# Two dense attentions: the order of a unit's last sums and the next unit's first scores, and the time at which the bank of totals is copied

## Chip, cores and metric

The kernel runs on one core of a Trainium2 chip. The metric is the device time of one execution in microseconds. The program is one launch for a batch of four images; its four layers run one after the other for each image, and a hardware loop goes over the images.

## The reference, cut to what matters

Each image has 128 channels and 64 x 64 = 4096 positions. Four layers follow each other:

- layer 0: a non-local block with one head of 64 features: `f = theta^T phi`, `a = softmax(f)`, `y = a g^T`, then a projection and a residual
- layer 1: a transformer block whose attention has 4 heads of 32 features over the 4096 positions: `scores = q^T k * scale`, `attn = softmax(scores)`, `out = attn v`, then the projection and an MLP
- layer 2: a wavelet block with a top-k attention on 1024 positions, a convolution branch and an MLP
- layer 3: a gated convolution block with a patch-wise Fourier filter

The two dense softmax attentions over 4096 x 4096 scores, in layers 0 and 1, are what the change touches.

## The kernel before, in words

Every engine has its own program, written out by hand, and the engines are joined by semaphores alone. An attention is cut into units: in layer 0 a unit is 1024 queries (4 units an image), in layer 1 it is 512 queries of a pair of heads (16 units an image, pair 0 and pair 1 of one chunk of queries in turn). A unit has two passes.

Pass A finds the maximum of every query's row. TensorE makes 64 tiles of 128 queries by 512 keys in PSUM banks 0 and 1 (`l1_tile`, L381; `l0_tiles`, L342 to L345). VectorE reduces each (`maxima`, L1131) and gives the bank back through `tile_free`; with two banks, a tile waits for the reduction of the tile two before it. After the 64th, VectorE negates and splits the maxima (L1137 to L1141), TensorE turns them into rows (L450), and VectorE copies the rows beside the queries (L1144), so that the scores of pass B come out with the maximum already subtracted.

Pass B runs in 32 steps of 128 keys. In step s TensorE makes the scores of step s + 1 (`l1_scores`, L389; `l0_scores`, L352 and L353) in banks 2 and 3 or 4 and 5 in turn, ScalarE takes the exponential of both banks in one instruction (`exp`, L797) into one of four buffers P, and TensorE multiplies the exponentials by the values and adds up in bank 6 (`over_keys`, L360). The totals of the softmax are added up in bank 7: GpSimd adds the P buffers (L1085 in layer 1, in pairs; L1061 in layer 0), and TensorE multiplies what comes of it by ones (also L360; in the trace these read ARENA and SM). In layer 1 the sums of two steps go together in the odd step. In step 31 there are four matmuls over the keys for bank 6 and four for bank 7, and the last of them raises `p_used`.

`unit` interleaves pass A of unit k + 1 with pass B of unit k in TensorE's program, by the fixed plan `TILE_PLAN`: two or three tiles, the scores of the next step and the sums of this one in each step, no tile after step 28. The first scores of unit k + 1 (`first_scores`) stand before the sums of step 31 in layer 0, and behind all of step 31 in layer 1. The first unit of an image has no pass B beside it and the last one no pass A.

Between two units the banks 6 and 7 are emptied. In layer 1 ScalarE, after exponential 0 of the new unit, waits for `p_used` and copies the lower half of both banks, one after the other (`l1_take`, L834), and then goes on with exponential 1. VectorE adds the upper halves to the copies (`l1_add`, L1157): that of bank 6 after the new pass A's second reduction, that of bank 7 after the sixth (`t in (1, 5)`). The first releases bank 6 (`o_free`), for which TensorE waits before the sums of step 1; the second releases bank 7 (`z_free`), for which it waits in step 6. In layer 0 ScalarE copies both banks whole (`l0_take`, L827) after exponential 0, when `p_used` and `sum_used` have come, and releases both with `o_free`. Later VectorE divides the sums by the totals (`divide`, L1168 and L1172).

These are the functions that the diff touches, and what calls them.

Of the kernel before, what the change touches and what calls it, by code (L numbers as in the profile page):

```python
# [14 lines left out]
CH = 512  # L15
# [70 lines left out]
def build(nc, x, weights, consts, out, nb=B):  # L86
    nc.disable_value_cache = True
    ctx = ExitStack()
    with ctx:
# [237 lines left out]
        def _(pe):  # L327
# [38 lines left out]
            def l0_sums(ub, s):  # L366
                pe.wait_ge(L0.p_ready, ub * STEPS + (s + 3))
                if s == 0:
                    pe.wait_ge(L0.o_free, ub + 1)
                last = over_keys(6, [GT[:, s, :]] * 2, halves(P[s % 4]), s == 0, s == STEPS - 1)  # L370
                if s == STEPS - 1:
                    last = over_keys(7, [ONES[:, 0:64]] * 2, halves(P[s % 4]), True, False)
                last.then_inc(L0.p_used, 1)
                if s == STEPS - 1:
                    pe.wait_ge(L0.p_summed, ub * L0_SUMS + (L0_SUMS + 3))
                    over_keys(7, [ONES[:, 0:64]] * 2, halves(PSUMS[0]), False, True).then_inc(L0.sum_used, 1)
# [17 lines left out]
            def l1_sums(pair):  # L394
# [3 lines left out]
                def sums(ub, s):  # L398
                    if s % 2 == 1:
# [5 lines left out]
                        last = over_keys(6, values(s - 1), two, j == 0, j == STEPS // 2 - 1)  # L405
                        if j >= L1_SUMS:
                            last = over_keys(7, [ONES[:, 0:32]] * 4, two, False, j == STEPS // 2 - 1)
# [10 lines left out]
            def unit(L, at, ua=None, a_tile=None, a_col=None, a_scores=None, ub=None, b_scores=None, b_col=None,  # L418
# [22 lines left out]
                for s in range(STEPS):  # L441
# [17 lines left out]
                    if ub is not None:  # L459
                        b_sums(ub, s)  # L460
                    tiles(max(planned - 2, 0))
                if L is L1 and ua is not None and ub is not None:
                    first_scores()
# [323 lines left out]
        def _(act):  # L787
# [3 lines left out]
            act.sem_inc(L0.o_free, 1)  # L791
            act.sem_inc(act_counted, 2)
# [7 lines left out]
            def l0_exps(u, take=None):  # L800
                for s in range(STEPS):
# [5 lines left out]
                    if s == 0 and take is not None:  # L807
                        take()

            def l1_exps(u, scale, take=None):  # L810
                for s in range(STEPS):
# [7 lines left out]
                    if s == 0 and take is not None:  # L819
                        take()  # L820

            def l0_take(u, c):
                act.wait_ge(L0.p_used, u * STEPS + (STEPS + 4))
                act.wait_ge(L0.sum_used, u + 2)
                act.sem_inc(wait_passed, 1)
                for bank, to in ((6, Y0), (7, Z0)):
                    last = go(to[:, bass.ds(c, 1), :].rearrange("p a n -> p (a n)"), PS[:, bank, :], ACT.Copy)  # L827
                last.then_inc(L0.o_free, 1)

            def l1_take(u, pair, col):  # L830
                act.wait_ge(L1.p_used, u * (STEPS // 2) + (STEPS // 2 + 2))
                act.sem_inc(wait_passed, 1)
                for bank, to in ((6, O1), (7, Z1)):
                    go(to[64 * pair:64 * pair + 64, bass.ds(col, CH)], PS[0:64, bank, :], ACT.Copy).then_inc(L1.taken, 1)  # L834

            act_at = [0]
            with act.Fori(0, nb) as b:
# [10 lines left out]
                with act.Fori(1, NCH // 2) as q:  # L848
                    l0_exps(u0 + q, lambda: l0_take(u0 + q - 1, q - 1))
                l0_take(u0 + (NCH // 2 - 1), NCH // 2 - 1)  # L850
# [38 lines left out]
                l1_exps(u1 + 1, scale, lambda: l1_take(u1, 0, 0))  # L889
                with act.Fori(1, NCH) as q:  # L890
                    l1_exps(u1 + q * 2, scale, lambda: l1_take(u1 + q * 2 - 1, 1, q * CH - CH))
                    l1_exps(u1 + q * 2 + 1, scale, lambda: l1_take(u1 + q * 2, 0, q * CH))
                l1_take(u1 + (2 * NCH - 1), 1, N - CH)
# [216 lines left out]
        def _(dve):  # L1110
# [702 lines left out]
```

## Time and profile before

| | us |
|---|---|
| median of 3 runs | 10383.24 (10381.53 to 10385.8) |
| the profiled execution's own time | 10380.15 |
| its span, first to last instruction | 10378.4 |
| TensorE busy (matmuls), VectorE, ScalarE, GpSimd | 7559.5 (73%), 6905.0 (67%), 4943.5 (48%), 3407.6 (33%) |
| mean granted TensorE clock, as a share of full speed | 0.854 |

Of the two windows that group 2 below shows, the first is layer 0's attention of image 0, the second layer 1's; the other three images look alike. Busy shares are averages over stages with different limits, so they say little by themselves.

All the times in the rows are microseconds from the start of the span. A timeline row is: start, length, engine, line, operation, output <- input, shape, count; in square brackets the idle time of the engine before it and what ended that. Rows that follow each other on an engine and have one line are merged into one, with their count.

### The profile page before, as it was taken

The numbers are of one execution on the slowest core, as the hardware profiler recorded it, in microseconds if no ns is written. First come the engines' busy times: TensorE is split into PE (matmuls) and PEld (weight loads), VectorE is DVE, ScalarE is ACT, GpSimd is POOL, SyncE is SP. The second block draws the span as 40 slices with busy tenths as digits, with TensorE's granted clock in tenths as the row PEclk, the third lists the DMA queues.
The fourth block names the chain that finished last, engine by engine and source line by source line (L and its number), as shares of the span: only waits on it lengthen the run. The fifth ranks groups of instructions, "written<-read, shape, count | busy, mean of one in ns | idle before, by whom it ended". The sixth has DMA issues, their size and how long they took to land.

```text
span 10378.4 us, 126106 instructions
## 1 busy us (share of the span) xinstructions
PE 7559.5 (73%) x34312; PEld 2213.1 (21%) x34312; DVE 6905.0 (67%) x11997; ACT 4943.5 (48%) x6300; POOL 3407.6 (33%) x1547
## 2 busy tenths in 40 slices
PE   8889995337888999533698899953369889995336
PEld 2222221003222222100322222210032222221003
DVE  5367775885536777588653677758855367775885
ACT  3335554662333555576233355547623335554762
POOL 5635551000463555100046355510005635551000
PEclk9989997668998999766899899976689989997668
DMA  0010000000001000000000000000000000000000
GB/s 24 1 25 1 1 1 0 1 1 8 9 1 25 1 1 1 0 1 1 9 9 3 22 1 1 1 0 1 1 11 6 6 19 1 1 1 0 1 1 9
DMA packets 20434, 53.01 MB, mean 5 GB/s; under 512 B 6305, under 2 KB 6305, under 8 KB 18593
## 3 DMA queue, kind: packets, MB, share of 16 engines
q1 hardware_dynamic: 10656, 33.21, 1.0%
q10 hardware_dynamic: 9216, 12.60, 0.5%
q8 instruction: 318, 5.21, 0.2%
q14 instruction: 244, 1.99, 0.1%
HBM read 12.23 MB, written 8.39 MB: 2 GB/s over the span
## 4 chain that ended last, share of the span: by engine, by line
PE 52%; DVE 18%; issue 15%; ACT 7%; POOL 3%; DVEq 2%; ACTq 2%; DMA 0%; POOLq 0%; SPq 0%; PEldq 0%
PE PS L360 18%; PE PS L381 9%; DVE SM L1131 6%; PE PS L389 6%; POOL ARENA L1061 3%; ACT ARENA L797 2%; PE PS L342 2%; ACT XIN L935 2%; PE PS L352 2%; PE PS L353 2%; DVE XIN L1398 1%; PE PS L772 1%; PE PS L343 1%; DVE ARENA L1405 1%; ACTq L874 1%
## 5 line engine op out<-in xcount | busy, mean ns | idle before, releaser
L1131 DVE TENSOR_REDUCE SM<-PS 128x1 f32<-128x512 f32 x5120 | 3294.3, 684 | 1452.6 <-PE PS L381 872.2
L797 ACT ACTIVATE ARENA<-PS 128x1024 f32<-128x1024 f32 x2560 | 2609.6, 1023 | 2941.3 <-PE PS L389 1819.2
L1085 POOL TENSOR_TENSOR ARENA<-ARENA 128x1024 f32<-128x1024 f32 x896 | 2112.3, 2358 | 2194.8 <-ACT ARENA L797 1734.1
L381 PE MATMUL PS<-ARENA 96*128 96x512 f16 x4096 | 1599.2, 401 | 237.4 <-DVE SM L1131 133.7
L360 PE MATMUL PS<-ARENA 128*32 128x512 f32 (+1 forms) x10240 | 1658.7, 613 | 148.2 <-ACT ARENA L797 138.6
L935 ACT ACTIVATE XIN<-ARENA 128x1024 f16<-128x1024 f32 x1056 | 1197.2, 1136 | 480.9 <-DVE ARENA L1410 404.2
L1061 POOL TENSOR_TENSOR ARENA<-ARENA 128x1024 f32<-128x1024 f32 x480 | 1129.1, 2352 | 832.0 <-ACT ARENA L797 809.2
L389 PE MATMUL PS<-ARENA 98*128 98x512 f16 x4096 | 1233.3, 383 | 9.2 <-ACT ARENA L797 4.9
L1096 POOL MEMSET ARENA<- 128x1156 f32 x12 | 12.3, 1064 | 2591.0 <-DVEq L287 2591.0
L381 PEld LDWEIGHTS PS<-ARENA 96*128 96x128 f16 x4096 | 376.3, 97 | 2054.8 <-DVE SM L1131 1894.2
L360 PE MATMUL PS<-ARENA,SM 128*32 128x512 f32 (+1 forms) x4736 | 647.1, 604 | 13.5 <-POOL ARENA L1061 13.5
L607 PE MATMUL PS<-ARENA,K 128*96 128x512 f32 x256 | 165.0, 807 | 647.5 <-DVE ARENA L1309 573.5
L1335 DVE TENSOR_SCALAR_CACHE_REDUCE ARENA<-ARENA 128x1024 f16<-128x1024 f32 x480 | 582.3, 1275 | 16.7 <-issue 16.7
L389 PEld LDWEIGHTS PS<-ARENA 98*128 98x128 f16 x4096 | 379.9, 99 | 379.5 <-issue 111.7
L634 PE MATMUL PS<-ARENA 98*128 98x512 f16 x512 | 210.1, 544 | 343.3 <-DVE ARENA L1315 204.2
L643 PE MATMUL PS<-ARENA 128*32 128x512 f32 x1024 | 204.6, 885 | 311.9 <-DVE ARENA L1315 309.3
L360 PEld LDWEIGHTS PS<-ARENA 128*32 128x32 f32 (+1 forms) x10240 | 263.9, 113 | 751.5 <-issue 380.3
L352 PE MATMUL PS<-ARENA 128*128 128x512 f16 x1024 | 397.8, 388 | 5.0 <-DVE ARENA L1144 5.0
L353 PE MATMUL PS<-ARENA 66*128 66x512 f16 x1024 | 393.8, 385 | 0.0
L342 PE MATMUL PS<-ARENA 128*128 128x512 f16 x1024 | 348.7, 394 | 52.7 <-DVE SM L1131 27.7
L1315 DVE SCALAR_TENSOR_TENSOR ARENA<-PS,ARENA 128x1024 f32<-128x1024 f32 x256 | 296.7, 1216 | 53.9 <-ACT ARENA L962 51.8
L1398 DVE SCALAR_TENSOR_TENSOR XIN<-ARENA 128x1024 f32<-128x1024 f32 x256 | 324.5, 1273 | 1.5
(266 smaller groups left out, 7604.5 us busy)
## 6 DMA issues: line engine op xcount, KB each, us to landing
ARENA<-XIN SPq DMA_DIRECT2D x192, 64.0 KB, 2.1
ARENA<-XIN ACTq DMA_DIRECT2D x192, 64.0 KB, 2.1
XIN<-x_dram SPq DMA_DIRECT2D x4, 2048.0 KB, 7.9
out_dram<-X SPq DMA_DIRECT2D x4, 2048.0 KB, 8.5
W<-weights_dram SPq DMA_DIRECT2D x1, 2211.5 KB, 7.9
K<-consts_dram SPq DMA_DIRECT2D x1, 1536.0 KB, 11.2
```

The costliest lines, as they stand in the source:

```text
L342: mm(PS[:, first + i, :], QA[:, rows], KA[:, chunk((t + i) % NCH)], start=True, stop=False)
L352: mm(o, KA[:, s * BLK:(s + 1) * BLK], QA[:, cols], start=True, stop=False)
L353: last = mm(o, KB[0:66, s * BLK:(s + 1) * BLK], QB[0:66, cols], start=False, stop=True)
L360: last = mm(PS[rows * i:rows * i + rows, bank, :], lhs, rhs, start=first, stop=last_one)
L381: return mm(PS[:, t % 2, :], QS[h][0:96, bass.ds(col + r * BLK, BLK)], KS[h][0:96, chunk(m)], start=True, stop=True)
L389: last = mm(PS[:, 2 + 2 * (s % 2) + i, :], KS[h][0:98, s * BLK:(s + 1) * BLK], QS[h][0:98, bass.ds(col, CH)], start=True, stop=True)
L797: go(P[s % 4].rearrange("p (i n) -> p i n", i=2), PS[:, 2 + 2 * (s % 2):4 + 2 * (s % 2), :], ACT.Exp, scale=scale).then_inc(L.p_ready, 1)
L935: go(JUNK[2 + counts[0] % 2], SROW[:, t, :], ACT.Sign, bias=point[:, t:t + 1], scale=factor, accum_out=CNT[:, t:t + 1]).then_inc(act_count ...
L1061: nc.gpsimd.tensor_tensor(PSUMS[0], P[0] if s == 1 else PSUMS[0], P[s % 4], ALU.add).then_inc(L0.p_summed, 1)
L1085: nc.gpsimd.tensor_tensor(PSUMS[j % 3], P[2 * j % 4], P[(2 * j + 1) % 4], ALU.add).then_inc(L1.p_summed, 1)
L1131: v.tensor_reduce(MX[:, t // 8, t % 8:t % 8 + 1], PS[:, t % banks, :], AX.X, ALU.max).then_inc(L.tile_free, 1)
L1335: v.tensor_scalar(JUNK[counts[0] % 2], SROW[:, t, :], MID[:, t:t + 1], None, ALU.is_ge, ALU.add, accum_out=CNT[:, t:t + 1]).then_inc(dve_c ...
```

## The change

In layer 1, where a unit k + 1 follows, the first scores of unit k + 1 are issued inside the sums of step 31 of unit k: after the four products for bank 6, before the four for bank 7. `p_used` is still raised by the last product for bank 7.

In both layers ScalarE copies bank 6 after exponential 0 as before, but bank 7 only after exponential 2. In layer 0 bank 6 is therefore released without a wait for `sum_used`, and bank 7 gets a release of its own, `z_free`, which TensorE waits for in step 31, before the first product of that unit for bank 7; the division waits for `z_free` in layer 0 too. In layer 1 VectorE's addition of bank 7 moves from after the sixth reduction to after the eighth.

```
 l0_sums:
                 if s == STEPS - 1:
+                    pe.wait_ge(L0.z_free, ub + 1)
                     last = over_keys(7, [ONES[:, 0:64]] * 2, halves(P[s % 4]), True, False)
 l1_sums:
-                def sums(ub, s):
+                def sums(ub, s, between=None):
                         last = over_keys(6, values(s - 1), two, j == 0, j == STEPS // 2 - 1)
+                        if between is not None:
+                            between()
                         if j >= L1_SUMS:
                             last = over_keys(7, [ONES[:, 0:32]] * 4, two, False, j == STEPS // 2 - 1)
 unit:
                     if ub is not None:
-                        b_sums(ub, s)
+                        if L is L1 and ua is not None and s == STEPS - 1:
+                            b_sums(ub, s, first_scores)
+                        else:
+                            b_sums(ub, s)
                     tiles(max(planned - 2, 0))
-                if L is L1 and ua is not None and ub is not None:
-                    first_scores()
 ScalarE:
+            act.sem_inc(L0.z_free, 1)
 l0_exps, l1_exps:
-                    if s == 0 and take is not None:
-                        take()
+                    if s in (0, 2) and take is not None:
+                        take(s == 2)
-            def l0_take(u, c):
-                act.wait_ge(L0.p_used, u * STEPS + (STEPS + 4))
-                act.wait_ge(L0.sum_used, u + 2)
-                for bank, to in ((6, Y0), (7, Z0)):
-                    last = go(..., PS[:, bank, :], ACT.Copy)
-                last.then_inc(L0.o_free, 1)
+            def l0_take(u, c, totals):
+                if not totals:
+                    act.wait_ge(L0.p_used, u * STEPS + (STEPS + 4))
+                    go(Y0..., PS[:, 6, :], ACT.Copy).then_inc(L0.o_free, 1)
+                else:
+                    act.wait_ge(L0.sum_used, u + 2)
+                    go(Z0..., PS[:, 7, :], ACT.Copy).then_inc(L0.z_free, 1)
-            def l1_take(u, pair, col):
+            def l1_take(u, pair, col, totals):
+                if not totals:
+                    act.wait_ge(L1.p_used, u * (STEPS // 2) + (STEPS // 2 + 2))
+                go((Z1 if totals else O1)..., PS[0:64, 7 if totals else 6, :], ACT.Copy).then_inc(L1.taken, 1)
 VectorE, maxima:
-                    if odd_steps is not None and t in (1, 5):
-                        odd_steps(t == 5)
+                    if odd_steps is not None and t in (1, 7):
+                        odd_steps(t == 7)
 divide:
-                    dve.wait_ge(L.z_free if L is L1 else L.o_free, taken)
+                    dve.wait_ge(L.z_free, taken)
```

## Rows read from the trace of the kernel before

**Rows 1.** The page: the chain that ended last, its shares of the span by line.
```profile
PE PS L360 18%; PE PS L381 9%; DVE SM L1131 6%; PE PS L389 6%; POOL ARENA L1061 3%; ACT ARENA L797 2%; PE PS L342 2%; ACT XIN L935 2%; PE PS L352 2%; PE PS L353 2%; DVE XIN L1398 1%; PE PS L772 1%; PE PS L343 1%; DVE ARENA L1405 1%; ACTq L874 1%
```

**Rows 2.** Windows: length; busy PE, PEld, DVE, ACT, POOL (count); granted clock; DMA; GB/s.
```profile
96.00:453.00 357.00, 346.24 (x1448) 89.14 (x1446) 144.07 (x234) 133.20 (x133) 274.77 (x117) 1.00 0.00 1
...
616.00:1574.00 958.00, 884.42 (x5069) 229.82 (x5071) 700.93 (x1127) 509.88 (x517) 499.69 (x212) 0.99 0.00 1
```

**Rows 3.** The chain that ended last, around a change of units: start, length, what.
```profile
996.11 0.59 ACT ARENA L834
```

**Rows 4.** Timeline of TensorE, the change into unit 6 of image 0.
```profile
990.68 0.61 PE L389 MATMUL PS<-ARENA 98*128 98x512 f16 x2
991.21 1.07 PE L360 MATMUL PS<-ARENA,SM 128*32 128x512 f32 x8
992.39 1.07 PE L360 MATMUL PS<-ARENA 128*32 128x512 f32 x8
993.28 1.04 PE L360 MATMUL PS<-ARENA,SM 128*32 128x512 f32 x8
994.25 0.60 PE L389 MATMUL PS<-ARENA 98*128 98x512 f16 x2
994.69 0.38 PE L381 MATMUL PS<-ARENA 96*128 96x512 f16 x1
...
998.36 1.07 PE L360 MATMUL PS<-ARENA 128*32 128x512 f32 x8 [1.40 <-ACT ARENA L797]
...
1001.18 0.39 PE L381 MATMUL PS<-ARENA 96*128 96x512 f16 x1 [0.26 <-DVE SM L1131]
...
1002.63 0.39 PE L381 MATMUL PS<-ARENA 96*128 96x512 f16 x1 [0.62 <-DVE SM L1131]
```

**Rows 5.** Timeline of ScalarE, the same change of units.
```profile
995.06 1.02 ACT L797 ACTIVATE ARENA<-PS 128x1024 f32<-128x1024 f32 x1 [2.72 <-PE PS L389]
...
997.20 1.94 ACT L797 ACTIVATE ARENA<-PS 128x1024 f32<-128x1024 f32 x2
1000.22 1.02 ACT L797 ACTIVATE ARENA<-PS 128x1024 f32<-128x1024 f32 x1 [1.08 <-PE PS L389]
```

**Rows 6.** Timeline of VectorE, the same change of units.
```profile
995.11 1.34 DVE L1131 TENSOR_REDUCE SM<-PS 128x1 f32<-128x512 f32 x2 [3.12 <-PE PS L381]
...
1001.16 0.69 DVE L1157 TENSOR_TENSOR XIN<-PS,XIN 64x512 f32 x1
1001.88 1.89 DVE L1131 TENSOR_REDUCE SM<-PS 128x1 f32<-128x512 f32 x3
1004.38 0.69 DVE L1131 TENSOR_REDUCE SM<-PS 128x1 f32<-128x512 f32 x1 [0.61 <-PE PS L381]
```

**Rows 7.** Timeline of all engines, the change into unit 7 of image 0.
```profile
1057.64 1.34 DVE L1131 TENSOR_REDUCE SM<-PS 128x1 f32<-128x512 f32 x2 [3.11 <-PE PS L381]
...
1060.63 1.06 PE L360 MATMUL PS<-ARENA 128*32 128x512 f32 x8 [1.12 <-ACT ARENA L797]
...
1068.36 1.07 PE L360 MATMUL PS<-ARENA 128*32 128x512 f32 x8
```

**Rows 8.** Timeline of all engines, the change into image 0's last unit.
```profile
1561.48 1.07 PE L360 MATMUL PS<-ARENA 128*32 128x512 f32 x8
...
1567.19 1.94 PE L360 MATMUL PS<-ARENA 128*32 128x512 f32 x8 [1.34 <-ACT ARENA L797]
```

**Rows 9.** Timeline of all engines, layer 0's change into its last unit.
```profile
382.94 0.38 PE L353 MATMUL PS<-ARENA 66*128 66x512 f16 x1
...
383.65 1.02 ACT L797 ACTIVATE ARENA<-PS 128x1024 f32<-128x1024 f32 x1
```

**Rows 10.** Timeline of TensorE and a window, the change into unit 2 of image 0.
```profile
743.73 1.39 PE L360 MATMUL PS<-ARENA 128*32 128x512 f32 x8 [1.40 <-ACT ARENA L797]
...
753.55 1.06 PE L360 MATMUL PS<-ARENA 128*32 128x512 f32 x8
...
743.00:752.00 9.00, 7.91 (x28) 1.66 (x29) 5.67 (x10) 3.56 (x4) 4.69 (x2) 0.62 0.00 0
```

More of the change, by code:

```diff
@@ L818, in l1_exps @@
                     exp(L1, u, s, scale)
-                    if s == 0 and take is not None:
-                        take()
-            def l0_take(u, c):
-                act.wait_ge(L0.p_used, u * STEPS + (STEPS + 4))
-                act.wait_ge(L0.sum_used, u + 2)
-                act.sem_inc(wait_passed, 1)
-                for bank, to in ((6, Y0), (7, Z0)):
-                    last = go(to[:, bass.ds(c, 1), :].rearrange("p a n -> p (a n)"), PS[:, bank, :], ACT.Copy)
-                last.then_inc(L0.o_free, 1)
-            def l1_take(u, pair, col):
[L831 to L834, printed above, removed]
+                    if s in (0, 2) and take is not None:
+                        take(s == 2)
+            def l0_take(u, c, totals):
+                if not totals:
+                    act.wait_ge(L0.p_used, u * STEPS + (STEPS + 4))
+                    act.sem_inc(wait_passed, 1)
+                    go(Y0[:, bass.ds(c, 1), :].rearrange("p a n -> p (a n)"), PS[:, 6, :], ACT.Copy).then_inc(L0.o_free, 1)
+                else:
+                    act.wait_ge(L0.sum_used, u + 2)
+                    act.sem_inc(wait_passed, 1)
+                    go(Z0[:, bass.ds(c, 1), :].rearrange("p a n -> p (a n)"), PS[:, 7, :], ACT.Copy).then_inc(L0.z_free, 1)
+            def l1_take(u, pair, col, totals):
+                if not totals:
+                    act.wait_ge(L1.p_used, u * (STEPS // 2) + (STEPS // 2 + 2))
+                    act.sem_inc(wait_passed, 1)
+                go((Z1 if totals else O1)[64 * pair:64 * pair + 64, bass.ds(col, CH)], PS[0:64, 7 if totals else 6, :],
+                   ACT.Copy).then_inc(L1.taken, 1)
             act_at = [0]
@@ L848, in _ @@
                 with act.Fori(1, NCH // 2) as q:
-                    l0_exps(u0 + q, lambda: l0_take(u0 + q - 1, q - 1))
-                l0_take(u0 + (NCH // 2 - 1), NCH // 2 - 1)
+                    l0_exps(u0 + q, lambda z: l0_take(u0 + q - 1, q - 1, z))
+                for z in (False, True):
+                    l0_take(u0 + (NCH // 2 - 1), NCH // 2 - 1, z)
                 stage_end(act, b, act_at)
@@ L888, in _ @@
                 l1_exps(u1, scale)
-                l1_exps(u1 + 1, scale, lambda: l1_take(u1, 0, 0))
+                l1_exps(u1 + 1, scale, lambda z: l1_take(u1, 0, 0, z))
                 with act.Fori(1, NCH) as q:
-                    l1_exps(u1 + q * 2, scale, lambda: l1_take(u1 + q * 2 - 1, 1, q * CH - CH))
-                    l1_exps(u1 + q * 2 + 1, scale, lambda: l1_take(u1 + q * 2, 0, q * CH))
-                l1_take(u1 + (2 * NCH - 1), 1, N - CH)
+                    l1_exps(u1 + q * 2, scale, lambda z: l1_take(u1 + q * 2 - 1, 1, q * CH - CH, z))
+                    l1_exps(u1 + q * 2 + 1, scale, lambda z: l1_take(u1 + q * 2, 0, q * CH, z))
+                for z in (False, True):
+                    l1_take(u1 + (2 * NCH - 1), 1, N - CH, z)
                 stage_end(act, b, act_at)
```

## The prediction

> **What bounds the kernel now.** I read the page first, then windows, then the chain of waits, then timelines of single engines. On the page the chain that ended last is to be looked at by line: L360, the line that all the products over the keys share, leads it with 18% of the span [rows 1]. The windows tell the two attentions apart: in layer 0's TensorE is busy for 346 of 357 us, in layer 1's for 884 of 958, at a granted clock of 1.00 and 0.99 of full speed (the 2.4 GHz level) [rows 2]. So layer 0 has hardly a pause to win, and layer 1 has some 74 us an image. Part of it lies at the changes of units. There the chain leaves TensorE and goes through ScalarE's copy L834 [rows 3], and TensorE stands still before the sums of step 1: 1.40 us into even units, 1.12 into odd ones, 1.34 into the last [rows 4, 7, 8]. An image has 15 such changes: 7 into even units (2 to 14), 7 into odd ones (1 to 13), 1 into unit 15, which has no pass A beside it. The change at 992 stands for 28 in the span, the one at 1057 for 28, the one at 1561 for 4.
>
> **Step 1, the first scores ahead of the totals (into an even unit).** Before, bank 6's products start at 992.39, bank 7's 0.89 later, the first scores 0.97 after those (a switch from f32 to f16), tile 0 another 0.44 later, at 994.69; a switch the other way, from scores to f32 products, takes 0.53 (990.68 to 991.21) [rows 4]. In the new order: scores at 992.39 + 0.97 = 993.36, bank 7 at 993.89, tile 0 at 993.89 + 0.97 = 994.86. The scores come 0.89 earlier and tile 0 0.17 later, the price of two more switches. Exponential 0 starts 0.81 after its scores (994.25 to 995.06) [rows 4, 5]: 994.17, end 995.19. Bank 7's products take 1.04 and end at 994.93, so `p_used` still comes before the exponential's end and holds up nothing.
>
> A rule that speaks against this order: the Trainium skill, "TensorE: Matmul & The Clock Gate", Part 3 (packing small matmuls), lets a weight load run under a matmul in flight only where the row groups differ, and all of these reach into every row group (98 and 128 rows). Its section on LDWEIGHTS gives columns / 1.2 GHz, an estimated 0.107 us for 128 columns, thus 0.21 for two switches instead of the 0.17 of the rows; by it the sum would be 60 x 0.04 = 2.4 us smaller.
>
> **Step 2, one copy instead of two ahead of exponential 1.** The copy of bank 6 takes 0.59 [rows 3]: 995.2 to 995.8. Step 1's scores follow tile 0 by one issue, 0.22 (half of the 0.44 that two scores take), at 995.08, and exponential 1 is there 0.81 later at most: 995.89 to 996.91; before it began at 997.20 [rows 5]. What is late next is VectorE. It starts 0.42 after tile 0 (994.69 to 995.11): 995.28; two reductions take 1.34, the addition of bank 6 starts 0.03 later and takes 0.69 (the length of the other addition) [rows 6]: it ends at 997.34. From the end of what releases it to the sums' start I take 0.14 (exponential 1 ended at 998.22, the sums started at 998.36) [rows 4, 5]: 997.48. **Gain 0.88.** Into an odd unit the same sum from 1057.64 + 0.17 gives 1060.01 against 1060.63 [rows 7]: **gain 0.62**, less because ScalarE was less late there.
>
> The copy of bank 7 goes after exponential 2, where ScalarE has a pause of 1.08 before exponential 3 [rows 5]; 0.59 fits. If it did not, exponential 3 would be late by what is over, and with it the sums of step 3.
>
> **Step 3, the addition of bank 7 two reductions later.** Before, it takes VectorE from 1001.16 to 1001.85, ahead of the seventh reduction; tile 8 needs that reduction's bank and stands still for 0.62 [rows 4, 6]. Count from the sums of step 1 (998.36 before). Reduction 5 (counted from 0) ends at 2.77. Now reductions 6 and 7 follow 0.65 apart (1.34 for two is 0.65 + 0.69) and end at 3.42 and 4.07, the addition runs from 4.10 to 4.79 beside the f32 products of step 3, and reductions 8 and 9 start at 4.82 and 5.47. Before, reduction 9 started at 1004.38, which is 6.02. Tile 8 is issued 0.79 earlier (tile 7 + 0.66 against 1002.63), but tile 11 has to wait for reduction 9, so what stays is **0.55**. Bounds: nothing, if the addition only moves the pause, and 0.79. I take 0.55. Bank 7 is wanted in step 6 only, over 1 us after the addition's end.
>
> Behind this, every engine's program is what it was, all of them ahead by the same 1.2 to 1.4 us, and a unit's pace is set by how TensorE and VectorE hand two banks to each other, not by anything that comes at a fixed time; so the gain is kept to the unit's end.
>
> **Step 4, into unit 15.** No tiles and no reductions: exponential 0 starts 1.79 after bank 6's products (0.97 + 0.82), ends at 2.81, the copy runs to 3.41, exponential 1 starts 0.10 before that (two in a row overlap by as much: 1.94 for two of 1.02), at 3.31, ends at 4.33, sums at 4.47 after 1561.48. Before they came 5.71 after [rows 8]. **Gain 1.24.**
>
> **Step 5, layer 0.** Between units with both passes TensorE is busy to 97% [rows 2] and ScalarE waits for it: nothing. Into the last unit exponential 1 starts at 383.65, right behind the copies, but the last matmul of its scores started at 382.94 and took 0.38 [rows 9], so at most 0.33 an image, 1.3 in all; I take 0. The new wait for `z_free` has been satisfied 30 steps before, 16 times in the span: from nothing to half a group of products, 0.45, were TensorE's loads held up by it: 0 to 7 us. I take 0, as the existing waits before the sums cost nothing when satisfied. The division waits some exponentials longer, with most of a unit's time to spare.
>
> **The sum.** An image: 7 x (0.88 + 0.55) + 7 x (0.62 + 0.55) + 1.24 = 19.4. Four: 77.8. The profiled execution took 10380.15, which makes 10302.4; it lies 3.1 below the median of the runs, so I forecast 10305 for the median.
>
> **The rivals.**
> *The addition only moves (15%).* Step 3 gives nothing, because the pause at tile 8 comes back whole at tile 10 or 11. For it: VectorE has the same work. Against: before, it idles 0.61 at 1004.38 for want of a tile. 7 x 1.50 + 1.24 = 11.7 an image, 47 in all: 10336.
>
> *The clock gets steadier too (12%).* In image 0 the products after the change into unit 2 took 1.39 instead of 1.06, and from the sums of step 1 to those of step 5 it took 9.82 where a normal one takes 7.73 (1060.63 to 1068.36): the granted clock was 0.62 of full speed there, so a good part of it at the 1.2 GHz level, behind a pause of 1.40 [rows 7, 10]; in the last unit a group took 1.94 instead of 1.07 after 1.34 [rows 8]. If the shorter pauses take these away in all images: 4 x (2.09 + 0.87) = 12 more, 10293. Beside this, the Trainium skill, "TensorE: Matmul & The Clock Gate", section "A second HAM failure mode: psum-queue depth-cycling", says that small pauses between groups of matmuls make the clock swing. By that rule fewer pauses mean fewer drops; but the trace has the same 1.40 at 998.36 without one, so it decides little here.
>
> *No change that can be measured (7%).* Another wait takes the place: were the copy of bank 6 held by `p_used`, or exponential 0 by something other than its scores, and step 3 gave nothing, only the second copy's 0.49 (0.59 less the 0.10 of overlap) would leave the path, against 0.17 for the later tile 0: 60 x 0.32 = 19 us, 10364. Against it: bank 7 ends 0.26 ahead of the exponential.
>
> *Slower (4%).* The clock goes the other way. The scores now split the products at each change, and TensorE still pauses there. A drop costs 2.09 each (above). It decides from (78 + 21) / 2.09 = 47 of the 60 changes; at all 60 it costs 125, making 10383 + 125 - 78 = 10430. For it: drops do stand at changes of units. Against it: the pauses shrink from 1.40 to some 0.4 (less the 0.88 of step 2 and the 0.17 of step 1), and layer 1's granted clock is 0.99 in spite of them.
>
> **The numbers.** Forecast 62%: 10305, by itself 10290 to 10325. Low end: step 3 at 0.79 (92 in all), the clock's 12 and layer 0's 1.3 make 105: 10278. High end: 47, less 7 for the new waits and 8 for four more drops, leaves 32: 10351. A measurement of this kernel tells 0.2%, 21 us, from no change. Faster by more: 62 + 15 + 12 = 89%; within: 7%; slower: 4%.
>
> **What would show it.** Right: exponential 0 at some 994.2 on the scale of the even change, one copy between exponentials 0 and 1, one after exponential 2; the pause before the sums of step 1 down to about 0.4 and released by VectorE's L1157; no wait of 0.62 at tile 8; units of layer 1 shorter by 1.2 and 1.4; layer 0's stretch unchanged. Wrong: that pause still released by ScalarE, a wait at tile 10 as long as the one that went, clock drops at more changes, or a longer layer 0.

## The result and the profile after

The changed kernel takes 10268.09 us in the median of four runs (10264.72 to 10276.01); the kernel before, measured beside it, 10384.52 (10381.53 to 10404.44). The ratio is 0.9886, 95% interval 0.9874 to 0.9898: faster by 116 us, where 78 were forecast. The prediction is wrong in size: the direction is as it says and the waits that it names went, but the time lies 10 us under its low end of 10278. The profiled execution took 10276.01, its span is 10274.2 (10378.4 before), at a mean granted clock of 0.855 (0.854 before).

First the windows of the changed kernel, with the columns of [rows 2]. The second one ends, like the one before it at 1574, some 10 us after the last unit's exponential 0; the rest of that unit, to 1612 before and 1587 after, lies outside both.

```profile
97.30:453.60 356.30, 345.32 (x1447) 88.97 (x1446) 145.36 (x234) 133.22 (x134) 275.03 (x117) 1.00 0.00 1
...
616.00:1551.00 935.00, 882.76 (x5083) 227.98 (x5081) 699.22 (x1127) 515.09 (x519) 502.06 (x213) 1.00 0.00 1
```

Layer 0's stretch is as it was: 356.3 long, TensorE busy for 345. In layer 1's, TensorE works as long as before (882.8 against 884.4), but in 935 us instead of 958: its idle time fell from 73.6 to 52.2. What went shows in the waits of TensorE from 616 to 1612, which holds all of image 0's layer 1 (us in total, times, longest). Before:

```profile
PE PS L381 <- DVE SM L1131: 27.1, 86, 0.6
PE PS L360 <- ACT ARENA L797: 25.8, 38, 1.4
```

And the same view of the changed kernel (L382, L1141, L802 and L1167 are the old L381, L1131, L797 and L1157):

```profile
PE PS L382 <- DVE SM L1141: 21.5, 87, 0.5
PE PS L360 <- ACT ARENA L802: 7.8, 23, 0.9
PE PS L360 <- DVE ARENA L1167: 4.7, 14, 0.3
```

The products waited 25.8 us for ScalarE's exponentials; now they wait 7.8 for these and 4.7 for VectorE's addition, 14 times, 0.3 each: one at each change but the last. The waits of tiles for VectorE fell by 5.6, the 0.4 at each of 14 changes that the later addition of bank 7 takes away.

The timeline of TensorE at the change that answers to [rows 4]:

```profile
982.98 1.06 PE L360 MATMUL PS<-ARENA 128*32 128x512 f32 x8
983.98 0.61 PE L390 MATMUL PS<-ARENA 98*128 98x512 f16 x2
984.51 1.06 PE L360 MATMUL PS<-ARENA,SM 128*32 128x512 f32 x8
985.51 0.39 PE L382 MATMUL PS<-ARENA 96*128 96x512 f16 x1
...
988.06 1.07 PE L360 MATMUL PS<-ARENA 128*32 128x512 f32 x8 [0.33 <-DVE ARENA L1167]
...
990.89 0.39 PE L382 MATMUL PS<-ARENA 96*128 96x512 f16 x1 [0.26 <-DVE SM L1141]
...
994.13 0.39 PE L382 MATMUL PS<-ARENA 96*128 96x512 f16 x1 [0.21 <-DVE SM L1141]
...
995.10 1.06 PE L360 MATMUL PS<-ARENA 128*32 128x512 f32 x8
```

The first scores stand between the two banks' products, 1.00 after bank 6's. From the start of bank 6's products to the sums of step 1 it is 5.08 (5.97 before), and the pause ahead of them is 0.33 instead of 1.40, with VectorE as its releaser. The 0.62 at tile 8 is gone; of it 0.21 comes back at a later tile. From the sums of step 1 to those of step 5 it is 7.04, 7.74 before.

ScalarE at this change, as [rows 5]:

```profile
984.79 1.02 ACT L802 ACTIVATE ARENA<-PS 128x1024 f32<-128x1024 f32 x1 [1.86 <-PE PS L390]
985.84 0.59 ACT L841 ACTIVATE ARENA<-PS 64x512 f32 x1
986.45 1.02 ACT L802 ACTIVATE ARENA<-PS 128x1024 f32<-128x1024 f32 x1
987.72 1.03 ACT L802 ACTIVATE ARENA<-PS 128x1024 f32<-128x1024 f32 x1 [0.24 <-PE PS L390]
988.77 0.59 ACT L841 ACTIVATE XIN<-PS 64x512 f32 x1
989.92 1.02 ACT L802 ACTIVATE ARENA<-PS 128x1024 f32<-128x1024 f32 x1 [0.57 <-PE PS L390]
```

One copy after exponential 0, one after exponential 2; exponential 3 comes 0.57 after the second, on scores and not on ScalarE. And VectorE, as [rows 6]:

```profile
985.94 1.34 DVE L1141 TENSOR_REDUCE SM<-PS 128x1 f32<-128x512 f32 x2 [3.36 <-PE PS L382]
987.31 0.69 DVE L1167 TENSOR_TENSOR ARENA<-PS,ARENA 64x512 f32 x1
988.04 1.29 DVE L1141 TENSOR_REDUCE SM<-PS 128x1 f32<-128x512 f32 x2
989.49 2.54 DVE L1141 TENSOR_REDUCE SM<-PS 128x1 f32<-128x512 f32 x4 [0.16 <-PE PS L382]
992.06 0.69 DVE L1167 TENSOR_TENSOR XIN<-PS,XIN 64x512 f32 x1
992.78 3.12 DVE L1141 TENSOR_REDUCE SM<-PS 128x1 f32<-128x512 f32 x5
```

The addition of bank 6 ends at 988.00, the sums start at 988.06. Four reductions in a row take 2.54 and five 3.12: one comes 0.61 after the other. That number matters below.

The change into an odd unit ([rows 7]) and the one into the last unit ([rows 8]) in the timeline of the changed kernel:

```profile
1043.92 1.06 PE L360 MATMUL PS<-ARENA 128*32 128x512 f32 x8
...
1049.01 1.06 PE L360 MATMUL PS<-ARENA 128*32 128x512 f32 x8 [0.33 <-DVE ARENA L1167]
...
1538.81 1.07 PE L360 MATMUL PS<-ARENA 128*32 128x512 f32 x8
...
1543.28 1.07 PE L360 MATMUL PS<-ARENA 128*32 128x512 f32 x8 [0.91 <-ACT ARENA L802]
```

Into the odd unit 5.09 pass from bank 6's products to the sums, 5.71 before. Into the last unit 4.47 pass, 5.71 before; the products that follow take 1.07, where in [rows 8] they took 1.94. In the last unit the kernel before also has a pause that [rows 8] does not show, ahead of step 2's scores and 0.6 before the one of 1.34:

```profile
1565.24 0.60 PE L389 MATMUL PS<-ARENA 98*128 98x512 f16 x2 [0.87 <-ACT ARENA L797]
```

With the first scores early it is gone: in the changed kernel's last unit the pause of 0.91 stands alone.

### The profile page after: what moved, and what is told of

It is laid out like the page before. It is cut to its first block, busy times and chain, and to the rows that moved or that the text cites. A ratio compares the mean times of both kernels' runs of the same rounds, so it can differ in the third digit from the quotient of the medians.

```text
span 10274.2 us, 126139 instructions
## 1 busy us (share of the span) xinstructions
PE 7544.4 (73%) x34312; PEld 2203.1 (21%) x34312; DVE 6903.6 (67%) x11997; ACT 4958.9 (48%) x6300; POOL 3407.4 (33%) x1547
## 4 chain that ended last, share of the span: by engine, by line
PE 52%; DVE 20%; issue 15%; ACT 6%; POOL 3%; DVEq 3%; ACTq 2%; DMA 0%; POOLq 0%; SPq 0%; PEldq 0%
PE PS L360 18%; PE PS L382 9%; DVE SM L1141 7%; PE PS L390 6%; POOL ARENA L1071 3%; PE PS L342 2%; ACT XIN L945 2%; PE PS L352 2%; ACT ARENA L802 2%; PE PS L353 2%; DVE XIN L1408 1%; PE PS L776 1%; PE PS L343 1%; DVE ARENA L1415 1%; ACTq L883 1%
## 5 line engine op out<-in xcount | busy, mean ns | idle before, releaser
L1141 DVE TENSOR_REDUCE SM<-PS 128x1 f32<-128x512 f32 x5120 | 3287.5, 684 | 1403.2 <-PE PS L382 822.8
L802 ACT ACTIVATE ARENA<-PS 128x1024 f32<-128x1024 f32 x2560 | 2615.8, 1023 | 2838.5 <-PE PS L390 1709.9
L382 PE MATMUL PS<-ARENA 96*128 96x512 f16 x4096 | 1599.5, 401 | 207.1 <-DVE SM L1141 110.4
L1106 POOL MEMSET ARENA<- 128x1156 f32 x12 | 12.3, 1064 | 2582.6 <-DVEq L287 2582.6
L382 PEld LDWEIGHTS PS<-ARENA 96*128 96x128 f16 x4096 | 376.1, 97 | 2050.9 <-DVE SM L1141 1857.0
```

Source lines behind the costliest of these rows:

```text
L382: return mm(PS[:, t % 2, :], QS[h][0:96, bass.ds(col + r * BLK, BLK)], KS[h][0:96, chunk(m)], start=True, stop=True)
L802: go(P[s % 4].rearrange("p (i n) -> p i n", i=2), PS[:, 2 + 2 * (s % 2):4 + 2 * (s % 2), :], ACT.Exp, scale=scale).then_inc(L.p_ready, 1)
```

## The experiments

Two ideas were to be told apart: that the gain is time taken off the chain at each change (the forecast), and that a part of it is TensorE's clock. A half-rate stretch below is a stretch in which the granted clock is 0.50 of full speed, the 1.2 GHz level. The one behind the change into unit 2 of image 0, in the kernel before, with the columns of [rows 2]:

```profile
744.30:751.10 6.80, 6.44 (x25) 1.19 (x17) 4.24 (x7) 2.26 (x3) 4.25 (x2) 0.50 0.00 0
```

It starts 0.6 after the pause of 1.40 has ended; the granted clock during the pause (742.3 to 743.7) is still 1.00.

A further question was which of the three edits brings what. The table gathers what all runs gave. The kernels did not all run on one chip, so their medians compare best by the ratio, which is taken to the kernel before, run beside each. A unit is measured from its exponential 0 to the next unit's; "even" and "odd" are the lengths that the units 3 to 13 of layer 1 have where no half-rate stretch stands; the last unit from its exponential 0 to the start of its last one, in the four images. "Layer 1" is the sum over four images from the first exponential to the last, against the profile of the kernel before. All kernels compute everything.

| kernel | median us | ratio (95%) | even / odd unit | last unit | layer 1 |
|---|---|---|---|---|---|
| before | 10384.5 | 1 | 62.54 / 63.73 | 46.96, 46.85, 48.06, 46.96 | 0 |
| before_again | 10384.2 | 1.0004 (0.9995 to 1.0013) | 62.55 / 63.73 | 48.01, 46.79, 46.85, 46.80 | +1.5 |
| after | 10268.1 | 0.9886 (0.9874 to 0.9898) | 60.96 / 62.39 | 45.28 x4 | -94.3 |
| after_again | 10274.4 | 0.9894 (0.9879 to 0.9909) | 60.96 / 62.39 | 45.28 x4 | -97.0 |
| scores_only | 10320.3 | 0.9936 (0.9920 to 0.9952) | 61.69 / 63.10 | 45.77 x4 | -56.4 |
| add_at_7_only | 10352.0 | 0.9965 (0.9953 to 0.9977) | 61.85 / 63.03 | 45.66, 47.83, 46.72, 49.27 | -21.7 |
| copies_together | 10285.6 | 0.9903 (0.9884 to 0.9922) | 60.99 / 62.41 | 45.77 x4 | -93.6 |
| add_at_5 | 10311.7 | 0.9926 (0.9909 to 0.9942) | 61.67 / 63.10 | 45.29 x4 | -56.7 |
| scores_last | 10308.6 | 0.9925 (0.9911 to 0.9938) | 61.37 / 62.63 | 48.77, 46.23, 48.76, 48.76 | -62.2 |
| exp1_waits | 10376.2 | 0.9993 (0.9983 to 1.0002) | 62.09 / 63.54 | 46.27, 49.86, 48.37, 48.37 | +2.9 |
| bank6_first | 10258.1 | 0.9876 (0.9861 to 0.9892) | 60.50 / 62.16 | 45.14 x4 | -117.1 |

**scores_only: the kernel before with the first scores early, and nothing else.**

```
-                        b_sums(ub, s)
+                        if L is L1 and ua is not None and s == STEPS - 1:
+                            b_sums(ub, s, first_scores)
+                        else:
+                            b_sums(ub, s)
...
-                if L is L1 and ua is not None and ub is not None:
-                    first_scores()
```

Expected:

> The kernel before, with only the first scores moved ahead of the totals; both copies stay behind exponential 0 and the addition of bank 7 behind the sixth reduction. By the steps of the prediction exponential 0 comes 0.89 earlier, tile 0 0.17 later, and with two copies ahead of it exponential 1 ends at 997.33 on the scale of the even change, just when VectorE's addition does (997.34): the sums of step 1 gain 0.88 and 0.62 as in the full change, 0.88 into the last unit, 4 x (7 x 1.50 + 0.88) = 46 us faster. Rival, the copies are the cost: without the split the second copy eats 0.49 of each gain, 60 x 0.4 = 24 us. If the pause decides the clock, the half-rate stretch after the change into unit 2 goes as well (about 6 more); if it does not, it stays.

(The hook in `l1_sums` that the change's diff shows belongs to this edit too.)

Measured: even units 0.85 shorter, odd 0.63, and no half-rate stretch at any change; layer 1 gains 56.4, 10 more than the 46 of the steps alone, as the 13 us that such stretches cost the kernel before are gone. The rival, by which the second copy eats half of the gain and 24 us are left, did not happen. The timeline of this kernel at its even change:

```profile
989.37 0.59 ACT L837 ACTIVATE ARENA<-PS 64x512 f32 x1
...
989.86 0.58 ACT L837 ACTIVATE XIN<-PS 64x512 f32 x1
...
990.46 1.94 ACT L800 ACTIVATE ARENA<-PS 128x1024 f32<-128x1024 f32 x2
990.84 0.69 DVE L1160 TENSOR_TENSOR ARENA<-PS,ARENA 64x512 f32 x1
...
991.62 1.06 PE L360 MATMUL PS<-ARENA 128*32 128x512 f32 x8 [0.36 <-DVE ARENA L1160]
```

Both copies still stand ahead of exponential 1, and yet the pause is 0.36 and VectorE its releaser. Exponential 1 (two in a row take 1.94, one 1.02) ends at 991.48 and the addition at 991.53: so the earlier scores alone bring ScalarE in front of VectorE. The 1.40 is gone without the split of the copies.

**add_at_7_only: the kernel before with the addition of bank 7 after the eighth reduction, and nothing else.**

```
-                    if odd_steps is not None and t in (1, 5):
-                        odd_steps(t == 5)
+                    if odd_steps is not None and t in (1, 7):
+                        odd_steps(t == 7)
```

Expected:

> The kernel before, with only VectorE's addition of bank 7 moved from behind the sixth to behind the eighth reduction. The profile of the changed kernel has 7.04 from the sums of step 1 to those of step 5 instead of 7.74, so 0.70 at each of 56 changes: 39 us. The prediction had 0.55: 31 us. Rival, the addition only moves the pause: 0. The pause of 1.40 before the sums of step 1 stays, so by the clock theory the half-rate stretch in unit 2 stays too.

Measured: units 0.69 and 0.70 shorter, more than forecast, and yet the sum is only 21.7 instead of 56 x 0.70 = 39: half-rate stretches stand at more changes. In the units 2 to 15 they cost 28 us here and 13 before, and the first units are 2 longer: 39 - 15 - 2 = 22. In this kernel's timeline, behind the pause that this kernel keeps:

```profile
995.28 1.54 PE L360 MATMUL PS<-ARENA 128*32 128x512 f32 x8 [1.40 <-ACT ARENA L797]
996.75 0.61 PE L381 MATMUL PS<-ARENA 96*128 96x512 f16 x1
997.15 1.06 PE L389 MATMUL PS<-ARENA 98*128 98x512 f16 x2
998.01 1.06 PE L381 MATMUL PS<-ARENA 96*128 96x512 f16 x2
999.43 0.39 PE L381 MATMUL PS<-ARENA 96*128 96x512 f16 x1 [0.36 <-DVE SM L1131]
```

Two scores take 1.06 instead of 0.60 and a tile 0.61 instead of 0.39, as at the 1.2 GHz level, until 999.4; the window from 995 to 1004 has a granted clock of 0.81, a part of it at either level. Of the 28 changes into even units 10 look so (products over 1.15), 4 in the kernel before. Three of the four last units hold a half-rate stretch too (47.83, 46.72 and 49.27 against 45.66).

**copies_together: the changed kernel with both of layer 1's copies after exponential 0.**

```
-                    if s in (0, 2) and take is not None:
-                        take(s == 2)
+                    if s == 0 and take is not None:
+                        take(False)
+                        take(True)
```

Expected:

> The changed kernel, with layer 1's two copies together behind exponential 0 again. By the steps of the prediction VectorE's addition and not ScalarE releases the sums of step 1, and exponential 1 would end no later than it (997.33 against 997.34 into even units, 0.25 ahead into odd ones), so only the last unit loses, some 0.36 x 4: 1 to 2 us slower than the changed kernel, about 114 faster than before. Rival, the copies are the cost: 60 x 0.49 = 29 us slower than the changed kernel.

Measured: units of 60.99 and 62.41, 0.03 and 0.02 longer than in the changed kernel, the last unit 0.49 longer. Layer 1 gains 93.6 of the 94.3. The split of the copies is worth 28 x 0.03 + 28 x 0.02 + 4 x 0.49 = 3.4 us (the median is 11 to 17 us higher, of which the layer 1 of the profile shows 0.7 to 3.4; the rest lies outside layer 1, where two executions of the changed kernel differ by 6.6, and has no cause shown).

**add_at_5: the changed kernel with the addition of bank 7 back after the sixth reduction.**

```
-                    if odd_steps is not None and t in (1, 7):
-                        odd_steps(t == 7)
+                    if odd_steps is not None and t in (1, 5):
+                        odd_steps(t == 5)
```

Expected:

> The changed kernel, with the addition of bank 7 behind the sixth reduction as before. By the 0.70 that the changed kernel's profile shows from step 1 to step 5 it is 56 x 0.70 = 39 us slower than the changed kernel, 77 faster than before; by the prediction's 0.55 31 slower. If the steps hang together (the addition costs less once the sums of step 1 come early), less than 20.

Measured: units of 61.67 and 63.10. The late addition is worth 0.71 a change, 56 x 0.71 = 39.8, and layer 1 lacks 94.3 - 56.7 = 37.6 (40.3 against the second execution). In the timeline of this kernel the old pause is back at tile 8:

```profile
995.37 0.69 DVE L1167 TENSOR_TENSOR XIN<-PS,XIN 64x512 f32 x1
...
996.10 1.89 DVE L1141 TENSOR_REDUCE SM<-PS 128x1 f32<-128x512 f32 x3
...
996.85 0.39 PE L382 MATMUL PS<-ARENA 96*128 96x512 f16 x1 [0.62 <-DVE SM L1141]
```

**after_again and before_again: both kernels once more**, to see what a stage that nothing touched does from one execution to the next.

Expected of the changed kernel:

> The changed kernel once more, unaltered, for a second profile and more times. In its first profile layer 1's attention was 94 us shorter in all than before and everything else together 11 us, and its median lies 8 below that profiled execution. If the 11 are the change's, they come again at the same places (the short stages between the two attentions and behind the second): 10 to 12. If they are the clock's drift, layer 1 repeats within 4 us and the rest comes out anywhere between 0 and -15.

Expected of the kernel before:

> The kernel before once more, unaltered, for a second profile. If the stages that the change does not touch drift from one execution to the next, they differ from the first profile by several us with both signs, as much as between the changed kernel and the one before; if their time is fixed by the program, by less than 2 us in all. Layer 1's units should repeat to 0.02 us except where a clock drop falls into one.

Measured: 10274.44 and 10384.15. From the third on, every unit of layer 1 that holds no half-rate stretch has the same length in both executions of a kernel, to 0.02. What the change does not touch is less steady: the stages between layer 0's last exponential and layer 1's first differ by 4.8 us between the two executions of the changed kernel, the last stages of the kernel before, behind layer 1's last exponential, by 4.8. The half-rate stretch into unit 2 is there again in all four images of the kernel before, and the one in the last unit too. Layer 1 repeats within 2.7 us, and the rest lies 3.3 us under the kernel before where it lay 9.9 under it the first time, as the second reading had it: what comes from outside layer 1 is not shown to be the change's.

**scores_last: the changed kernel with the first scores behind all of the unit's last products.**

```
-                        if L is L1 and ua is not None and s == STEPS - 1:
-                            b_sums(ub, s, first_scores)
-                        else:
-                            b_sums(ub, s)
+                        b_sums(ub, s)
...
+                if L is L1 and ua is not None and ub is not None:
+                    first_scores()
```

Expected:

> The changed kernel with the first scores behind all of step 31 again; copies apart and the addition of bank 7 behind the eighth reduction stay. Exponential 0 starts as before, one copy leaves the path: the sums of step 1 gain 0.43 into even units (VectorE's addition from 997.10 to 997.79 releases them at 997.93), 0.32 into odd ones, 0.45 into the last; 0.70 from step 3. 4 x (7 x (0.75 + 1.40) + 0.45) = 62 us faster than before, some 55 slower than the changed kernel. Rival, the copies are nothing: what the addition behind the eighth reduction alone gave, 35 to 39. The pause before the sums of step 1 stays near 0.9, so clock drops may stay.

Measured: 62.2 gained in layer 1, where 62 were expected. That they agree to 0.2 is in part luck: the units gained 1.17 and 1.10 where the expectation had 1.13 and 1.02, the stretches into unit 2 are gone (7 us), and the last and first units are 4 and 5 us longer than before by half-rate stretches. By the lengths of the units the early scores are worth 0.41 and 0.24 a change on top of the other two edits. The timeline of this kernel shows a pause of 0.92 ahead of the sums, released by the addition:

```profile
988.08 0.69 DVE L1166 TENSOR_TENSOR ARENA<-PS,ARENA 64x512 f32 x1 [0.64 <-ACT ARENA L840]
...
988.86 1.07 PE L360 MATMUL PS<-ARENA 128*32 128x512 f32 x8 [0.92 <-DVE ARENA L1166]
```

VectorE itself waits 0.64 for the copy of bank 6 here. So the 0.88 of the change is no sum of parts: early scores alone give 0.85, the split alone (62.54 - 61.37, less 0.70 for the addition) 0.47, both together 0.88, since behind either VectorE's addition is next. None of the 28 pauses of 0.92 into even units has slow products behind it, but all four last units hold a half-rate stretch, behind a pause of 0.86 (three of them are 48.8 long, one 46.2).

**exp1_waits: the changed kernel, with exponential 1 held until bank 6 has been added.** It puts the long pause back and leaves the order of everything as it is.

```
+                    if s == 1 and take is not None:
+                        act.wait_ge(L1.o_free, u + 1)
                     exp(L1, u, s, scale)
```

Expected:

> The changed kernel, but at each change of units in layer 1 ScalarE waits ahead of exponential 1 until VectorE has added bank 6. The scores, the copies and the late addition of bank 7 stay as in the changed kernel; only the pause before the sums of step 1 comes back, to about 1.4 to 1.6 us, at even and odd changes (in the changed kernel 0.3). Timing of the wait alone: VectorE's addition ends at 988.0 in the profile of the changed kernel, exponential 1 then takes 1.02, the sums start at some 989.2 instead of 988.06: 1.15 x 28 at even changes, 1.0 to 1.15 x 28 at odd ones, 60 to 64 in layer 1: layer 1 some 32 faster than the kernel before, median 10335 to 10345. Theory 1 (a TensorE pause of about 1.4 us at a change is what the half-rate stretches stand behind, whatever fills it): stretches of half rate, units of 63 to 65 us, come back behind some of the pauses, into unit 2 above all as in the kernel before, and add 2 each. Theory 2 (they came from the order of the products at the change, f32 totals ahead of the scores, or from the copy of both banks, and the pause has no part): all units keep 62.1 (even) and 63.4 (odd) and no change shows products of 1.4 us and more.

Measured: 10376.19, ratio 0.9993: the whole gain is gone, not 64 us of it. The wait by itself costs 1.13 to 1.15 a change and 0.99 in the last unit, 4 x (14 x 1.14 + 0.99) = 68; layer 1 lost 97. The other 29 are half-rate stretches: they cost 34, from which come off the 5 that two images of the changed kernel lose in their first unit and this execution does not. The timeline of TensorE in this kernel, two changes into even units:

```profile
742.04 1.76 PE L360 MATMUL PS<-ARENA 128*32 128x512 f32 x8 [1.47 <-ACT ARENA L802]
...
869.22 1.07 PE L360 MATMUL PS<-ARENA 128*32 128x512 f32 x8 [1.47 <-ACT ARENA L802]
```

And the windows behind them (columns as in [rows 2]):

```profile
742.00:751.00 9.00, 8.28 (x37) 2.09 (x41) 6.14 (x11) 4.65 (x6) 5.28 (x3) 0.81 0.00 0
869.00:878.00 9.00, 8.18 (x45) 2.27 (x45) 7.01 (x12) 5.68 (x7) 6.65 (x3) 1.00 0.01 2
```

The same pause of 1.47, once with a clock of 0.81 and products of 1.76 behind it, once with a full clock. It is there at 56 changes, with products over 1.15 behind 14 of them. So theory 1 stands for the units with both passes, and theory 2 falls: this kernel has the changed kernel's order and copies, and scores_last, with f32 totals ahead of the scores again and a pause of 0.92, has no stretch there. Over all profiles, products over 1.15 stand behind 4 of 28 pauses of 1.40 in each execution of the kernel before, behind 10 of 28 in add_at_7_only and 14 of 56 at 1.47; behind none of the 56 pauses of 0.33 to 0.36 us in each of after, after_again, add_at_5, copies_together and scores_only. Behind the 28 pauses of 1.12 into odd units there is none either, in three profiles. In all 32 cases the granted clock falls between 0.2 before the pause's end and 0.7 after it. So a long pause is needed in these kernels and is not enough; what picks the one in seven, in four or in three is open.

In the last unit it goes by all the time that TensorE stands still there, not by the one pause ahead of the sums. Where the first scores come late, the pause of 0.87 shown above comes 0.6 ahead of it: 0.87 + 1.34 has a stretch behind it in all 8 last units of the kernel before and in 3 of 4 of add_at_7_only, 0.87 + 0.86 in 4 of 4 of scores_last. Where the scores come early, one pause stands alone: 1.39 in scores_only and copies_together (0 of 8), 0.91 in after, after_again and add_at_5 (0 of 12), 0.76 in bank6_first (0 of 4), 1.9 in exp1_waits (3 of 4). These are counts of eleven profiles; no run set this sum by itself.

**bank6_first: a step beyond the change.** Now VectorE's addition of bank 6 is what the sums wait for, at 28 + 28 changes, so it is moved: bank 6's products get a signal of their own, ScalarE copies bank 6 ahead of exponential 0, and VectorE adds it ahead of the first reduction.

```
                         last = over_keys(6, values(s - 1), two, j == 0, j == STEPS // 2 - 1)
+                        if s == STEPS - 1:
+                            last.then_inc(L1.o_done, 1)
...
             def l1_exps(u, scale, take=None):
+                if take is not None:
+                    take(False)
...
+                if odd_steps is not None:
+                    odd_steps(False)
                 for t in range(64):
```

Expected:

> The changed kernel with one step more in layer 1: the last product for bank 6 raises a semaphore of its own, ScalarE copies bank 6 ahead of exponential 0 (where it stands idle for 1.86 us), and VectorE adds bank 6 ahead of the first reduction (where it stands idle for 3.36). The sums of step 1 then wait for exponential 1 and for tile 3, no more for the addition: 4.7 after bank 6's products instead of 5.08, 0.35 at each of 56 changes and 0.2 at 4: 20 us faster than the changed kernel, 10248. Rival, VectorE is the limit of the steps behind, and its 0.72 that goes out of them counts whole: 56 x 0.7 = 39. Rival, exponential 0 is held up by the copy ahead of it: nothing or slower.

Measured: 10258.12, 10 above the 10248 of the expectation, which had counted from the changed kernel's lower median of 10268; the ratios differ by 10 to 19 us. Neither rival happened. Its timeline at the even change:

```profile
981.52 1.06 PE L361 MATMUL PS<-ARENA 128*32 128x512 f32 x8
...
982.83 0.59 ACT L848 ACTIVATE ARENA<-PS 64x512 f32 x1 [1.36 <-PE PS L361]
...
983.44 1.02 ACT L805 ACTIVATE ARENA<-PS 128x1024 f32<-128x1024 f32 x1
983.81 0.69 DVE L1176 TENSOR_TENSOR ARENA<-PS,ARENA 64x512 f32 x1 [2.69 <-ACT ARENA L848]
...
986.26 1.06 PE L361 MATMUL PS<-ARENA 128*32 128x512 f32 x8
```

The copy and the addition lie in time in which ScalarE and VectorE waited for TensorE, and the sums come 4.74 after bank 6's products with no pause ahead of them. Units are 0.46 and 0.23 shorter than in the changed kernel, 20 to 23 us in layer 1. Its median is the lowest of all, 16 us under that of after_again on the same chip. The ratio's interval overlaps that of the changed kernel; the lengths of the units leave no doubt of the direction.

## Why the prediction was wrong in size

Two steps failed. Step 3 was sized at 0.55 where 0.70 was measured. And the clock's gain was put at nothing in the sum and made a rival to it, where the edits brought both. The rest of the distance lies outside the steps, and its cause stays open.

The 116 us, from the forecast's own terms. Layer 1 of the profile gained 94.3 where 77.8 were forecast; 9.9 came from outside it; 12.3 is the place of the two profiled executions among their runs.

**Step 1 held.** From bank 6's products to exponential 0: 1.81 (984.79 - 982.98), forecast 1.78. The products of bank 7 still end before the exponential does. Tile 0 comes 2.53 after bank 6's products, 2.30 before: 0.23 later where the rows gave 0.17. The estimate from the Trainium skill, "TensorE: Matmul & The Clock Gate", section on LDWEIGHTS, 0.21 for two switches, comes nearer, but by luck: it takes 128 columns for both, and the products for bank 7, to which one of the two switches goes, load 32 (128*32 in [rows 4]), which by the same rate makes an estimated 0.13 for the two. The rule on loads under a matmul in flight, which the prediction sets against this order, is not borne out within f16 work: the load for step 1's scores (98 rows) starts at 985.52, under tile 0's matmul (96 rows), which runs from 985.51 for 0.39.

**Step 2 held in its result, in part by luck.** Sums 0.89 and 0.62 earlier (forecast 0.88 and 0.62), released by VectorE's addition, as it said. Two small misses cancel: the addition ends at 5.02 after bank 6's products instead of 4.95, and the sums follow it by 0.06 instead of 0.14. What it gave as the cause was only half of it: scores_only and copies_together show that the split of the copies adds 0.03, as VectorE is next with or without it; only in the last unit does the split bring 0.49. The copy of bank 7 hides after exponential 2, as forecast.

**Step 3 is the term that was mis-sized: 0.70 instead of 0.55, 14 x 4 x 0.15 = 8.4 us.** Counted from the sums of step 1, the step has the reductions 6 and 7 end by 4.07, the addition run to 4.79 and reduction 9 start at 5.47. Measured: reduction 7 ends at 3.97 (989.49 + 2.54 - 988.06), the addition at 4.69, reduction 9 starts at 4.72 + 0.61 = 5.33; against 6.02 before that is 0.69. The mistake is the distance of two reductions, 0.65, read from one pair of 1.34 behind an idle time; the three of 1.89 in [rows 6] have (1.89 - 0.69) / 2 = 0.60, and the step used the pair for all three distances. That reduction 9 is what binds, and not tile 8, was right: 0.79 was not reached. add_at_5 gives 0.71, add_at_7_only 0.69 and 0.70, each for this step alone.

**Step 4 held**: 4.47 forecast, 4.47 measured, gain 1.24. **Step 5 held**: layer 0's four stretches came out 2.1 us shorter in one execution and 1.1 in the other, where the two executions of the kernel before differ by 1.1. In image 0's layer 0 all waits of the products over the keys end with an exponential and none with the copy that raises `z_free`.

**The clock's rival was set against the forecast, and it happened on top of it.** The units 2 lost 2.09, 1.42, 1.54 and 1.62 beyond the even unit's length before, the last units 1.33, 1.22, 2.43 and 1.33 beyond what step 4 leaves of them (45.28 + 1.24 - 0.89 = 45.63): 13.0 in all, 12 in the rival's sum, and none is left after. Against this, two images of this execution are some 5 longer in their first unit (63.5, from exponential 0 to 0), which leaves 8. That is not the change's doing: in every profile a half-rate stretch that began some 50 us ahead of layer 1's attention reaches into unit 0, and how far differs from image to image (64.34 once in before_again, 63.35 once in after_again). 77.8 + 8.4 + 8.0 = 94.2 of the 94.3. The prediction gave the rival 12% since the same 1.40 stands elsewhere without a half-rate stretch. exp1_waits shows what was wrong in that: one in seven of these pauses has such a stretch behind it, but no change into a unit with both passes had one without a pause of 1.4, so taking all these pauses away took all the stretches. In the last unit the early scores did it: the pause of 0.87 went with them. The rule that the prediction quotes from the Trainium skill, "TensorE: Matmul & The Clock Gate", section "A second HAM failure mode: psum-queue depth-cycling", that short idle times between groups of matmuls make the clock swing, points the same way; the counts of this case agree with it for the pauses of 1.40 and 1.47 (a part of them) and not for those of 0.33 and of 1.12 (none).

**The range left out what no step names.** It took the place of the kernel before's profiled execution among its runs (3.1 under the median) for that of the changed kernel's too: the one before lay 4.4 under the median of its four runs, the one after 7.9 over. And what lies outside layer 1's attention came out 9.9 shorter in this pair of executions, 3.3 in the other execution of the changed kernel, and 5.4 shorter from one execution of the kernel before to the other. The low end took the top of step 3 (its 92 is 91.2 by the step's own numbers) and the clock together, and nothing for this; with 10 us for it, it would have been 10268. The second set of runs, 10274.44, is 4 under the low end of the range, the first 10.

**The other rivals** did not happen. The addition does not only move: the pause that comes back is 0.21 of 0.62. No wait took the place of those removed but VectorE's 0.33. And the clock got steadier, not worse; add_at_7_only shows that it can go that way (10 stretches instead of 4 in the units with both passes) where the addition alone moves and the pause stays.

## What to carry to other kernels

Where a pause at a stage's change goes, look at what else stands behind it: here the 1.4 us that TensorE stood still cost their own length and, at one in seven, 1.4 to 2.1 more at half rate; where both follow from one pause, such an effect is added to the forecast, not set against it. Read a rhythm from the longest row of equal instructions (five in 3.12), not from a pair. Give the range a term for the stages that the change does not touch: here they moved by 5 to 7 us in all between two executions of one kernel. Before splitting one engine's work to free another, find out by one edit at a time which is late next: the early scores alone gave 0.85 of the 0.88.

## What the hardware showed that was not expected

Products at half rate in the midst of a full stage: behind the same pause of 1.40 us 4 of 28 times in one kernel, at the same four places in two executions (into unit 2 of each image), and 10 of 28 times when only VectorE's addition, 3 to 5 us behind the pause, was moved. Each such stretch makes its unit 1.3 to 2.7 us longer, the last one 1.1 to 3.6. In the last unit, stretches of this kind came behind two pauses of 0.87 and 0.86 close together (4 of 4) and stayed away behind a single one of 1.39 (0 of 8).

Where the clock does not fall, the units of layer 1 repeat to 0.02 us from one execution to the next, while the short stages between the attentions move by up to 5 us in the sum of four images.
